# Graph attention in two sparse layers: masked scores formed by TensorE from a small turned row with 0/1 pick matrices

### Which function is being tuned?

```python
def _L0_gnn_ref(item_embs, entity_embs, adj, W, a):
    scores = ((item_embs @ W) @ a[:64, 0])[:, None] + ((entity_embs @ W) @ a[64:, 0])[None, :]
    e = jnp.where(scores > 0, scores, 0.2 * scores)
    e = jnp.where(adj > 0, e, -9e15)
    return jax.nn.elu(_softmax(e, axis=1) @ entity_embs + item_embs)
...
h = jnp.maximum(_layernorm(x), 0.0)
x = x + _L0_gnn_ref(h, L0_gnn_entity_embs, adj, L0_gnn_W, L0_gnn_a)
h = jnp.maximum(_layernorm(x), 0.0)
x = x + _L1_gnn_ref(h, adj, L1_gnn_W, L1_gnn_a)     # the same scheme; the values are h @ W, and x is not added inside
```

### What does the change do?

Instead of 12 blocks of 130 sums per entry, VectorE writes a row of 2 x 125 numbers per entry and group: for each block its 10 group scores and its 13 row penalties, unsummed. TensorE turns this row in two transposes, ScalarE copies it to SBUF, and each of the 12 blocks of `wps` is a matmul of it with a fixed 0/1 matrix (`pick`) that adds one group score and one row penalty. The matrices are built once, in the first step. The penalties are stored in the buffer of the first layer's values, `V[0]`. In the first layer's step the scores stand between the second and third key piece, where they stood between the first and second. In the second layer each relu signals by itself, and the first row maximum of a group starts after two relus. TensorE's steps are no longer a hardware loop but written out.

```diff
+        MASK = GT * (CODES + ROWS)
+        HALF = MASK + GT // OWN * CODES + ROWS
         V = [sb("V0", [P, TILES, VF]), sb("V1", [P, TILES, VF])]
+        masks = V[0][:, :, :].rearrange("p t f -> p (t f)")[:, 0:GROUPS * OWN * HALF].rearrange("p (q e) -> p q e", q=GROUPS)
...
+        pick = sb("pick", [P, GT + OWN, MROWS])
+        pick_g = sb("pick_g", [P, GT + OWN])
+        pick_b = sb("pick_b", [P, GT + OWN])
...
+        maskT = attn[:, 0:OWN * P]
+        diag = attn[:, OWN * P:OWN * P + P]
...
+        def mask_of(q):
+            own = masks[:, q, :] if isinstance(q, int) else masks[:, bass.ds(q, 1), :].rearrange("p a e -> p (a e)")
+            return own.rearrange("p (h e) -> p h e", h=OWN)
...
+        def mask_bank(L):
+            return kbank if L else work[:, 0, :]
+        def pe_masks(pe, L, q):
+            pe.wait_ge(wt_ready[L], q + 1)
+            for h in range(OWN):
+                last = nc.tensor.transpose(mask_bank(L)[0:HALF, h * P:(h + 1) * P], mask_of(q)[:, h, :], ident)
+            last.then_inc(mask_turned[L], 1)
         def pe_scores(pe, L, q):
-            pe.wait_ge(wt_ready[L], q + 1)
+            pe.wait_ge(mask_copied[L], q + 1)
             for t in range(GT):
                 for c in range(CH):
-                    last = nc.tensor.transpose(wps[:, t, c * P:(c + 1) * P], wT[:, c * GT + t, 0:P], ident)
+                    which, h = (t, c) if c < OWN else (GT + t % OWN, t // OWN)
+                    last = nc.tensor.matmul(wps[:, t, c * P:(c + 1) * P], pick[0:HALF, which, 0:P],
+                                            maskT[0:HALF, h * P:(h + 1) * P], start=True, stop=True)
             last.then_inc(wps_ready[L], 1)
...
+                    pe_masks(pe, 0, v - LAG_T)
+                key_piece(v, 1)
+                if has(v, LAG_T):
                     pe_scores(pe, 0, v - LAG_T)
-                key_piece(v, 1)
                 key_piece(v, 2)
-            rolled(pe, 0, GROUPS, step, 4)
+            rolled(pe, 0, GROUPS, step, GROUPS)
...
+            pe_masks(pe, 0, g - 2)
             keep_busy_wide(8)
             pe_scores(pe, 0, g - 2)
             keep_busy_wide(8)
             pe_probs(pe, 0, g - 2)
             pe.wait_ge(pt_ready[0], g - 1)
+            pe_masks(pe, 0, g - 1)
             pe_scores(pe, 0, g - 1)
...
                 if has(v, -1):
+                    pe_masks(pe, 1, v + 1)
                     pe.wait_ge(leaky_done[1], v + 1)
                     pe_scores(pe, 1, v + 1)
...
-            rolled(pe, 0, GROUPS + 1, step1, 2, GROUPS - 1)
-
+            rolled(pe, 0, GROUPS + 1, step1, GROUPS, GROUPS - 1)
...
+        def copy_masks(act, L, q):
+            act.wait_ge(mask_turned[L], q + 1)
+            positive(act, wps_ready[L], q)
+            nc.scalar.copy(maskT[0:HALF, :], mask_bank(L)[0:HALF, 0:OWN * P]).then_inc(mask_copied[L], 1)
...
-            last.then_inc(relu_done[L], 1)
+                if L == 1:
+                    last.then_inc(relu_done[1], 1)
+            if L == 0:
+                last.then_inc(relu_done[0], 1)
...
                 copy_keys(v, 0)
+                if has(v, LAG_T):
+                    copy_masks(act, 0, v - LAG_T)
                 copy_keys(v, 1)
                 copy_keys(v, 2)
...
+                    copy_masks(act, 1, v + 1)
                 if has(v, 0):
                     act_exps(act, 1, v)
...
-            link = linker(dve, link_gt[L], q, 1)
             if L == 0:
                 dve.wait_ge(bits_ready, q + 1)
             elif isinstance(q, int) and q == 0:
                 dve.wait_ge(early_in, 16 * GROUPS * GT)
             dve.wait_ge(rows_in[L][k], (q - k + 2) * ((LATE if L else LISTS) * 8))
-            if isinstance(q, int):
-                off, bits = grpoff[:, q, :, :], bitpen[:, q, :, :]
-            else:
-                off, bits = (b[:, bass.ds(q, 1), :, :].rearrange("p a b c -> p (a b) c") for b in (grpoff, bitpen))
+            off = grpoff[:, q, :, :] if isinstance(q, int) else grpoff[:, bass.ds(q, 1), :, :].rearrange("p a b c -> p (a b) c")
             own = OWN * GT
-            nc.vector.scalar_tensor_tensor(gt[:, 0:own, :], off[:, 0:own, :], -BIG,
-                                           got[:, 0:own, F:F + 1].broadcast_to([P, own, CODES]), ALU.mult, ALU.add)
-            link(nc.vector.tensor_scalar(gt[:, own:NCH, :], off[:, own:NCH, :], -BIG, got[:, own, F:F + 1],
-                                         ALU.mult, ALU.add))
-            nc.vector.tensor_tensor(wT[:, 0:own, :].rearrange("p n (c r) -> p n c r", c=CODES), bc(gt[:, 0:own, :], 3, ROWS),
-                                    bc(bits[:, 0:own, :], 2, CODES), ALU.add)
-            nc.vector.tensor_tensor(wT[:, own:NCH, :].rearrange("p n (c r) -> p (n c) r", c=CODES),
-                                    bc(gt[:, own:NCH, :].rearrange("p n c -> p (n c)"), 2, ROWS),
-                                    bits[:, own:LISTS, :].broadcast_to([P, GT * CODES, ROWS]), ALU.add
-                                    ).then_inc(wt_ready[L], 1)
-            link.check()
+            nc.vector.scalar_tensor_tensor(
+                mask_of(q)[:, :, 0:GT * CODES].rearrange("p h (t c) -> p h t c", c=CODES),
+                off[:, 0:own, :].rearrange("p (h t) c -> p h t c", h=OWN), -BIG,
+                got[:, 0:own, F:F + 1].rearrange("p (h t) a -> p h t a", h=OWN).broadcast_to([P, OWN, GT, CODES]), ALU.mult, ALU.add)
+            nc.vector.tensor_scalar(mask_of(q)[:, :, MASK:HALF - ROWS],
+                                    off[:, own:NCH, :].rearrange("p (h t) c -> p h (t c)", h=OWN), -BIG, got[:, own, F:F + 1],
+                                    ALU.mult, ALU.add).then_inc(wt_ready[L], 1)
         def dve_guards(dve, L, q, k):
-            dve.wait_ge(relu_done[L], q + 1)
-            alone(dve)
+            if L == 0:
+                dve.wait_ge(relu_done[0], q + 1)
+                alone(dve)
             for t in range(GT):
+                if L == 1 and t < GT - 1:
+                    dve.wait_ge(relu_done[1], q * GT + min(t + 2, GT))
+                    alone(dve)
                 last = nc.vector.tensor_tensor_reduce(scores[:, t, :], wps[:, t, :], scores[:, t, :], 1.0, LOWEST, ALU.add, ALU.max,
                                                       accum_out=Mx[:, t:t + 1])
...
+            def pick_rows():
+                link = linker(dve, link_pick)
+                n = GT + OWN
+                which = group_no[:, 0:GT]
+                row = entry_no[:, 0:1]
+                nc.vector.tensor_scalar(pick_g[:, 0:GT], which, -float(CODES), row, ALU.mult, ALU.add)
+                nc.vector.tensor_scalar(pick_g[:, GT:n], which[:, 0:OWN], -float(CODES), row, ALU.mult, ALU.add)
+                nc.vector.tensor_scalar(pick_b[:, 0:GT], which, -float(ROWS), row, ALU.mult, ALU.add)
+                link(nc.vector.tensor_scalar(pick_b[:, GT:n], which[:, 0:OWN], 0.0, row, ALU.mult, ALU.add))
+                nc.vector.tensor_scalar(pick_g[:, GT:n], pick_g[:, GT:n], -float(MASK), None, ALU.add)
+                nc.vector.tensor_scalar(pick_b[:, 0:GT], pick_b[:, 0:GT], -float(GT * CODES), None, ALU.add)
+                link(nc.vector.tensor_scalar(pick_b[:, GT:n], pick_b[:, GT:n], -float(HALF - ROWS), None, ALU.add))
+                by_group = pick[:, :, :].rearrange("p n (c r) -> p n c r", c=CODES)
+                for i in range(n):
+                    last = nc.vector.tensor_scalar(by_group[:, i], bc(group_no, 2, ROWS), pick_g[:, i:i + 1], None, ALU.is_equal)
+                link(last)
+                for i in range(n):
+                    last = nc.vector.scalar_tensor_tensor(by_group[:, i], bc(top_no[:, 0:ROWS], 1, CODES), pick_b[:, i:i + 1],
+                                                          by_group[:, i], ALU.is_equal, ALU.add)
+                link(last)
...
-                link(nc.vector.tensor_scalar(bits, biti[:, :, :], 0.0, -BIG, ALU.is_le, ALU.mult))
+                if isinstance(q, int) and q == 0:
+                    dve.wait_ge(tab_out, 16)
+                nc.vector.tensor_scalar(mask_of(q)[:, :, GT * CODES:MASK].rearrange("p h (t r) -> p h t r", r=ROWS),
+                                        biti[:, 0:own, :].rearrange("p (h t) r -> p h t r", h=OWN), 0.0, -BIG, ALU.is_le, ALU.mult)
+                link(nc.vector.tensor_scalar(mask_of(q)[:, :, HALF - ROWS:HALF], biti[:, own:LISTS, :].broadcast_to([P, OWN, ROWS]),
+                                             0.0, -BIG, ALU.is_le, ALU.mult))
...
-                    dve.wait_ge(wps_ready[1], v + 1)
                     dve_masked(dve, 1, v + 1, 1 - k, rows(v + 1))
```

More of the change, by code:

```diff
@@ L142, in graph_attention @@
         biti = sb("biti", [P, LISTS, ROWS], i32)
-        bitpen = sb("bitpen", [P, GROUPS, LISTS, ROWS])
+        pick = sb("pick", [P, GT + OWN, MROWS])
+        pick_g = sb("pick_g", [P, GT + OWN])
+        pick_b = sb("pick_b", [P, GT + OWN])
         grpoff = sb("grpoff", [P, GROUPS, NCH, CODES])
-        gt = sb("gt", [P, NCH, CODES])
```

(16 more changed lines are left out.)

### Where does the old version spend its time?

How to read it: one execution, slowest core, us unless ns; L and a number is a source line. 1 busy time by engine, 2 the same in 40 slices (tenths; PEclk the granted TensorE clock), 3 DMA queues, 4 the chain that set the end, 5 groups by cost and what they waited for, 6 DMA issues and landing times.

```text
span 407.9 us, 7143 instructions
## 1 busy us (share of the span) xinstructions
PE 269.4 (66%) x2364; PEld 211.7 (52%) x2364; DVE 285.5 (70%) x998; ACT 154.5 (38%) x374; POOL 176.0 (43%) x184
## 2 busy tenths in 40 slices
PE   0114611856668697696885964869764878999980
PEld 0113411646457586484774853737632447887770
DVE  1852969769589888888888888653764268777652
ACT  3001140211342543626416434327640155666850
POOL 2011110383725518338154073777763777760000
PEclk9999999999959779689597795585985999698996
DMA  6999999139999697795991014111131111220010
GB/s 216 221 266 215 216 218 215 40 40 202 217 178 215 125 216 160 124 214 114 196 214 33 0 23 67 29 27 23 31 50 33 28 25 26 39 39 13 14 39 16
DMA packets 19570, 44.65 MB, mean 109 GB/s; under 512 B 11730, under 2 KB 12754, under 8 KB 15188
## 3 DMA queue, kind: packets, MB, share of 16 engines
q0 software_dynamic: 9216, 38.43, 47.6%
q1 hardware_dynamic: 5812, 2.67, 3.0%
q10 hardware_dynamic: 4512, 3.18, 2.3%
HBM read 74.61 MB, written 3.21 MB: 191 GB/s over the span
## 4 chain that ended last, share of the span: by engine, by line
PE 35%; DVE 23%; ACT 15%; DMA 10%; issue 9%; POOL 4%; ACTq 1%; SPq 1%; DVEq 0%; POOLq 0%
DMA A<-in_adj_dram 8%; PE sums L448 7%; PE work L440 6%; ACT attn L633 4%; PE work L431 4%; PE kbank L517 4%; POOL Vrows L360 4%; PE kbank L534 3%; DVE attn L848 2%; ACT attn L647 2%; ACT keys L688 2%; ACT y L654 2%; DVE slots L979 2%; PE low L501 2%; PE kbank L460 2%
## 5 line engine op out<-in xcount | busy, mean ns | idle before, releaser
L360 POOL DMA_INDIRECT Vrows<-value_table,idx_all x144 | 154.6, 1073 | 105.5 <-DVE idx_all L1047 50.1
L380 POOL DMA_DIRECT2D A<-in_adj_dram x32 | 20.8, 669 | 83.5 <-DMA A<-in_adj_dram 75.9
L448 PE MATMUL sums<-Vrows,attn 128*128 (+1 forms) x384 | 50.2, 292 | 6.1 <-ACT attn L647 6.1
L448 PEld LDWEIGHTS sums<-Vrows,attn 128*128 128x128 f32 x384 | 48.2, 206 | 10.7 <-issue 6.1
L460 PE MATMUL kbank<-before 128*128 128x512 bf16 x176 | 50.5, 429 | 0.5 <-ACT s L702 0.5
L969 DVE TENSOR_SCALAR edges<-A 128x4096 bf16<-128x4096 bf16 x32 | 39.5, 1237 | 15.3 <-DMA A<-in_adj_dram 14.3
L485 PE MATMUL low<-code_w,edges 128*128 128x10 bf16 x1024 | 31.1, 168 | 25.0 <-DVE edges L969 25.0
L679 ACT COPY codes<-low 128x320 f32<-128x320 f32 x32 | 13.3, 437 | 89.0 <-PE low L485 89.0
L485 PEld LDWEIGHTS low<-code_w,edges 128*128 128x128 bf16 x1024 | 31.4, 100 | 29.3 <-DVE edges L969 26.2
L633 ACT ACTIVATE attn<-work,s 128x384 f32<-128x384 f32 x64 | 32.0, 585 | 31.4 <-PE work L431 31.3
L640 ACT ACTIVATE attn<-attn,nguard 128x384 f32<-128x384 f32 x64 | 34.1, 606 | 25.6 <-DVE nguard L816 25.6
(11 more groups left out here) (163 smaller groups left out, 411.4 us busy)
## 6 DMA issues: line engine op xcount, KB each, us to landing
A<-in_adj_dram POOLq DMA_DIRECT2D x32, 1024.0 KB, 14.3
Vrows<-value_table,idx_all POOLq DMA_INDIRECT x144, 2.5
value_table<-V ACTq DMA_DIRECT2D x1, 1056.0 KB, 11.9
attn<-n_L_gnn_entity_embs_dram ACTq DMA_DIRECT2D x1, 1024.0 KB, 6.4
out_dram<-out_tiles ACTq DMA_DIRECT2D x8, 128.0 KB, 2.0
value_table<-V SPq DMA_DIRECT2D x1, 528.0 KB, 6.5
value_table<-V SPq DMA_DIRECT2D x2, 264.0 KB, 4.2
cst<-const_tables_dram SPq DMA_DIRECT2D x1, 483.0 KB
```

The costliest lines, as they stand in the source:

```text
L360: nc.gpsimd.indirect_dma_start(out=Vrows[:, q, c, :], out_offset=None, in_=tab[L][0:reach, :], in_offset=bass.IndirectOffsetOnAxis(ap=idx_ ...
L448: last = nc.tensor.matmul(nps[:, t, :], PT[:, c * GT + t, :], got[:, min(c * GT + t, OWN * GT), :], start=(c == 0), stop=(c == CH - 1))
```

### What were the times without the change?

| What | Value |
|---|---|
| median of three runs | 411.21 us (410.0 to 419.18) |
| the profiled execution: time, span | 409.8 us, 407.9 us |
| TensorE matmul, weight load busy | 66%, 52% of the span |
| VectorE, ScalarE, GpSimd busy | 70%, 38%, 43% |
| granted TensorE clock, mean | 0.858 of full |
| chain that ended last, by engine | TensorE 35%, VectorE 23%, ScalarE 15%, DMA 10% |

### What happened to the run time?

Run time went up by 8.7%.

The changed kernel takes 444.56 us (median of 10 runs, 441.41 to 447.45) against 412.54 us (407.26 to 424.11) for the kernel before on the same chip. Some executions of a kernel run at a lower granted clock and take some per cent longer (for the kernel before 413.87 us and more, against 407.26 to 411.21 for the others), and the ratios here leave them out. So the ratio is 1.087, 95% interval 1.081 to 1.092, and the changed kernel is slower, by about 35 us.

What follows compares the result with a forecast made beforehand. The prediction took a ring of TensorE and ScalarE to set the second layer's period, with VectorE beside it. Its terms, 411 - 2 + 15 + 8 + 6, gave about 438 us; it predicted 437 us, range 420 to 451.

Steps and rivals of the forecast that it cites:

- the first layer's term: First layer: longer scores delay the last key copy and VectorE's search, +8 us in six steps, and +6 us outside them.
- The second layer's ring: Second layer: TensorE and ScalarE set the 7.9 us period; it grows by about 3 us in five periods, +15 us.
- less 2 us at the start: Start of the second layer, where row maxima wait behind the late gather: 2 us come back.
- VectorE's relief wins little: Second layer: VectorE is beside the TensorE and ScalarE ring, so removing its additions, 1.24 + 0.69 us per group, wins little.
- strongest way to a faster kernel: VectorE paces the first layer, eight groups each lose 1.5 us, second layer breaks even: 399 us; faster by over 2%, 0.12.
- The earlier row maximum: Second layer: starting VectorE's row maximum earlier wins little, because VectorE is beside the ring; no separate size given.
- six steps, +8: First layer's steps: the last key copy and VectorE's search end some 1.5 us later, +8 us over six steps.
- +6 outside the steps: First layer, outside the steps: two more scores stand in the chain of waits with nothing to hide them, +6 us.
- the 1.3 of the sum: First layer, one step: its share of the +8 us claimed for six steps.

### Why was the prediction right?

The prediction was 437 us in a range of 420 to 451, slower with a chance of 0.79. Measured: 444.6 us, ratio 1.087. Direction, range and the mechanism held; the first layer's term of the sum was too small, and the second layer's came out in part because two misses cancelled.

**The main cause.** The masked scores stand on the path that sets the end, the alternation of TensorE and ScalarE, and the change lengthens them twice. Twelve fp32 transposes, 1.48 us in all per group, became twelve fp32 matmuls, 24 instructions and 2.92 us in all. Before them stand two transposes, a ScalarE copy and two waits, 0.90 us in the second layer. What it takes off VectorE was hardly on the path. The numbers that show it: issuing each transpose of the old kernel twice, and nothing else, cost 26 us (435.1 us), 20.9 of them in the first layer of its trace. With bf16 scores, masks turned and copied beside the values, and the third key piece ahead of the scores, the changed kernel took 406.7 us, ratio 0.986 to before, so these three hold most of the loss. Not sharply all of it: its bf16 scores, 0.83 us, are also shorter than the old transposes, 1.48 us, and over sixteen groups that could hide up to 10 us; a few us of the first layer's loss seem to be left (both estimates). By themselves the bf16 scores gave back 14 us (430.2 us) and the earlier masks 6 us (438.2 us).

**The second layer's ring** (values, scores, relus, copies; 7.9 us by the prediction's sum). Predicted growth about 3 us in five periods, +15, less 2 us at the start, so +13; measured 10.4 us against 8.0, that is +2.4 at the full clock, and 13.7 us for the whole second layer: 12.4 in six periods, 1.1 at the start, 0.2 at the end. Two misses cancel, and that is luck: scores grew by 1.44 and not 1.8, and nothing came back at the start (29.5 us before, 30.6 after). With VectorE's additions alone left out this start took 26.9 us in the one trace of it, so the relief did bring the 2 us back, and the longer scores and the handover, which stand in the chain there too, took more. Each cause alone made the period 9.3 us: the length alone in the old kernel, the handover in the old kernel, and the changed kernel with either of them taken away.

**VectorE's relief wins little.** Right, and in the whole it won nothing: with both additions left out, 1.93 us of VectorE work per group in sixteen groups, the old kernel took 410.1 against 408.7 us (ratio 1.004, 1.000 to 1.008). Its mean granted clock was lower (0.781 to 0.849 against 0.837 to 0.878), so what the relief is worth at an equal clock was not separated. The prediction's strongest way to a faster kernel, that a VectorE busy for 70% of the span paces the first layer, falls all the same. A busy share of 70% over the whole span did not tell what ended last.

**The earlier row maximum** (after two relus) and TensorE's program written out: the old kernel with these two alone took 406.7 us, ratio 0.993 (0.989 to 0.998). They belong to the small gains, not to the loss.

**The step of the prediction that failed** is the first layer's term: "six steps, +8" for the last key copy and the search behind it, and +6 outside the steps, 14 in all. Measured from the two traces, it is 24.5 us: 1.3 ahead of the steps, 14.5 in them and 8.7 behind them. The reasoning for a step was about right: the first key copy came earlier, the last one waited 2.95 us for the piece behind the scores, and the three steps whose value matmuls stay at the full clock are 0.1 to 0.8 us longer, less than the 1.3 of the sum. What the sum left out is the clock. It priced the new matmuls at the full clock (2.4 GHz). In the trace of the changed kernel two of five steps took 31.4 and 33.6 us where before they took 26.6 and 27.5, together 10.8 us: at the half level (1.2 GHz) their 24 value matmuls took 5.37 us in place of 2.87, and in the longer of the two the mean granted clock was 0.65. Behind the steps the last scores of the first layer took 5.39 us, where the group ahead of them took 2.84; the old transposes, 2.82 us at this place, were at the half level too, so the same doubling of the work cost 2.6 us there and not 1.4.

The old kernel with each transpose issued twice has the same picture: 20.9 us more in the first layer, two of five steps at 31.7 and 31.9 us. So longer scores are enough for it in that trace. They are not needed for it: the changed kernel with bf16 scores, 0.83 us long, has three steps of 29.7 to 31.5 us. What brings a low stretch was not separated, and each of these pictures is one traced execution.

### What carries over to other kernels?

Find the ring of engines that sets the period and price a change by what it adds there, at both levels of the clock. The busy share of an engine outside it (here 70%) says little: relieving VectorE by 31 us bought nothing in the whole. An fp32 matmul with a 0/1 matrix isn't a cheap copy: here it took twice the time of an fp32 transpose of the same block (2.92 against 1.48 us for twelve). A short copy between two engines costs more than its length (0.37 us here, and 1.3 us per period) where it stands in front of a long operation in an engine's program; place it behind the last long one instead.

### What did the runs show of the hardware?

Twelve fp32 transposes of 128 x 128 took 1.48 us at the full clock, twelve fp32 matmuls of 125 x 128 x 128 took 2.92 us (24 instructions, 0.24 us per matmul), and twelve bf16 ones 0.83 us (0.07 us). The ratio of the last two is 3.5. The Trainium skill, page "FP8 and Floating Point Precision", section "TensorE Precision Notes", says that true fp32 takes four passes through the array. The trace shows two instructions per matmul and no passes, and its ratio of 3.5 is near four.

The granted clock didn't stay the same between kernels. In the runs of the kernel with bf16 scores that took 428 to 431 us its mean was 0.742 to 0.791, where the changed kernel had 0.783 to 0.856; with its three low steps in the first layer this is a likely reason why it gave back less than its shorter matmuls. The Trainium skill, page "TensorE: Matmul & The Clock Gate", section "What's actually happening", describes the throttled clock as the default, which activity releases. These means don't follow TensorE's total work: the kernel before has the least of the three, 269.4 us of busy time, and the highest mean, 0.837 to 0.878, the bf16 kernel has 286.6 us and the lowest, and the changed kernel 309.1. No run here isolates the rule. Mean clock alone doesn't order the times: two runs of the changed kernel at 0.783 and 0.786 took 444.5 and 444.6 us, and one at 0.84 took 446.8.

The costs did not add up. The length alone cost 26 us and the handover with the moved scores of the first layer 24 us (one run), against 35 for the whole change; taken away singly (the handover in the second layer only) length and handover gave back 14 and 6 us, and both together with a later place for the first layer's scores 38. In the ring this can be seen: the relus wait for the later of scores and exponentials. For the first layer, and for the share of the key order, it was not separated.
